# Attention and expert feed-forward in one kernel: the first loads in halves, their casts dealt out anew, and two attention tiles of the first batch turned by DMA

## The diff under test

It touches almost only the first batch, and does these things:

- wqkb is loaded first, then ctx of the first batch in two halves; xT of the first batch is loaded in two halves as well.
- The high parts of ctx are cast half by half, on DVE and ACT. The first projections go half by half, and the query of the first tile has a bank of its own, so that ACT no longer waits for DVE between the last two casts.
- The first energies stand ahead of the second projection, and `turn_first(0)` ahead of its low part. The four matmuls on zeros after it are gone.
- DVE casts its half of xT after the second maximum and the first reciprocal, and no longer ahead of them.
- Attention tiles 2 and 3 of the first batch are split by rows on ACT and DVE and turned by two DMA transposes in the queue, ahead of the loads of wup, the next xT and wdown.
- The mix takes columns 0 to 256 as one piece, then columns 256 to 384 of three row tiles, then their last 128 columns, then the fourth row tile.
- The gates of two tiles go ahead of the third expert product, and the low part of y of tile 2 goes ahead of a maximum of the next batch.

```diff
-            load_ctx(0)
             sp.dma_start(wqkb[:], WqkbT).then_inc(wqk_in, 16)
+
+            sp.dma_start(ctx_sb[0][:, 0, :], ctxT[0][:, 0, :]).then_inc(ctx_in[0], 16)
+            sp.dma_start(ctx_sb[0][:, 1, :], ctxT[0][:, 1, :]).then_inc(ctx0b_in, 16)
             load_ctx(1)
-            load_xT(0)
+            sp.dma_start(xT_sb[:, halves[0], :], xT[0][:, halves[0], :]).then_inc(xT_in, 16)
+            sp.dma_start(xT_sb[:, halves[1], :], xT[0][:, halves[1], :]).then_inc(xT0b_in, 16)
             load_x(0)
             sp.dma_start(wexpg[:], Wexpg).then_inc(wexp_in, 16)
+            for m in (2, 3):
+                sp.wait_ge(attn0_split, m - 1)
+                sp.dma_start_transpose(attnT[:, :, m * P:(m + 1) * P], attn[:, m, :]).then_inc(attnT0_in[m - 2], 16)
             sp.dma_start(wup[:], WupT).then_inc(wup_in, 16)
             load_xT(1)
             sp.dma_start(wdown[:], WdownT).then_inc(wdown_in, 16)
...
+        first_parts = ((1, slice(0, L), proj_bank(0, 1)), (0, slice(0, P), big[3]), (0, slice(P, L), proj_bank(0, 0)))
...
-            def mix_first(tiles):
-                pe.wait_ge(turned_split, KT)
-                for t in tiles:
-                    mix_product(t, slice(2 * P, D)).then_inc(mix_ready, 1)
+            def mix_first():
+
+                pe.wait_ge(attnT0_in[0], 16)
+                for t in (0, 1, 2):
+                    mix_product(t, slice(2 * P, 3 * P))
+                pe.wait_ge(attnT0_in[1], 16)
+                for t in (0, 1, 2):
+                    mix_product(t, slice(3 * P, D)).then_inc(mix_ready, 1)
+                mix_product(3, slice(2 * P, D)).then_inc(mix_ready, 1)
...
             project_first()
+            energies_first()
             project_second_high()
-            energies_first()
-            project_second_low()
             pe.wait_ge(constants_ready, 2)
             turn_first(0)
-
-            keep_warm(low(0), 4)
+            project_second_low()
...
-                mix_product(t, slice(0, P))
-            turn_first(2)
-            pe.wait_ge(turned_split, 2)
-            for t in range(LT):
-                mix_product(t, slice(P, 2 * P))
-                if t == 0:
-                    turn_first(3)
-            mix_first((0, 1, 2, 3))
+                mix_product(t, slice(0, 2 * P))
+            mix_first()
             turn_y_first(0)
             energies(1, (0, 1, 2))
             turn_y_first(1)
             energies(1, (3,))
-            expert(0, (0, 1, 2))
-            gates(0)
+            expert(0, (0, 1))
+            gates(0, (0, 1))
+            expert(0, (2,))
+            gates(0, (2, 3))
...
# ACT
+            def attn_high_first(m):
+                act.wait_ge(row_scale0_ready, m - 1)
+                nc.scalar.mul(attn[:, m, 0:D], ex[:, m, :], row_scale[:, 0, m:m + 1]).then_inc(attn0_hi_ready, 1)
...
             exps(0, 2)
+            turned_high(1)
+            attn_high_first(2)
             exps(0, 3)
-            turned_high(1)
-            normalize_first(2)
-            normalize_first(3)
+            attn_high_first(3)
             weight_round(wexp_scaled, 1, wexp_hi[:, 0, :], wexp[:, 0, :], wexp_hi_ready)
-            turned_high(2)
+            qk_high(1)
             weight_round(wexp_scaled, 2, wexp_hi[:, 1, :], wexp[:, 1, :], wexp_hi_ready)
-            turned_high(3)
-            qk_high(1)
             weight_round(wexp_scaled, KT, wexp_hi[:, halves[1], :], wexp[:, halves[1], :], wexp_hi_ready)
             weight_scale(wexp_in, wgate, wgate_scaled)
             weight_high(wup_in, wup_hi[:], wup[:], wup_hi_ready)
...
# DVE
             maxima(0, 0)
-            dve.wait_ge(xT_in, 16)
-            nc.vector.tensor_copy(xT_hi[:, halves[1], :], xT_sb[:, halves[1], :]).then_inc(xT0_hi_ready, 1)
             maxima(0, 1)
             inverse_first(0)
+            dve.wait_ge(xT0b_in, 16)
+            nc.vector.tensor_copy(xT_hi[:, halves[1], :], xT_sb[:, halves[1], :]).then_inc(xT0_hi_ready, 1)
             maxima(0, 2)
             inverse_first(1)
             turned_low(0)
             maxima(0, 3)
-            inverse_first(2)
-            inverse_first(3)
+            scale_first(2)
             turned_low(1)
-            statistics1(0, (0, 1, 2))
-            turned_low(2)
-            statistics1(0, (3,))
-            turned_low(3)
+            attn_low_first(2)
+            scale_first(3)
+            statistics1(0, (0,))
+            attn_low_first(3)
+            statistics1(0, (1, 2, 3))
             variance1(0)
...
-                    maxima(b + 1, 0)
-                    y_low(b, 2)
+                    if b == 0:
+                        y_low(b, 2)
+                        maxima(b + 1, 0)
+                    else:
+                        maxima(b + 1, 0)
+                        y_low(b, 2)
```

More of the change, by code:

```diff
@@ L116, in build @@
         ctx_in = [sem(f"ctx_in{i}") for i in range(2)]
+        ctx0b_in, xT0b_in = sem("ctx0b_in"), sem("xT0b_in")
         x_in, xT_in = sem("x_in"), sem("xT_in")
@@ L127, in build @@
         wdown_scaled, wdown_hi_ready, wdown_split = sem("wdown_scaled"), sem("wdown_hi_ready"), sem("wdown_split")
+        ctx0a_hi_ready, ctx0b_hi_ready, ctx1_hi_ready = (
+            sem("ctx0a_hi_ready"), sem("ctx0b_hi_ready"), sem("ctx1_hi_ready"))
         ctx_hi_ready, ctx_split = sem("ctx_hi_ready"), sem("ctx_split")
@@ L130, in build @@
         xT_hi_ready, xT_split = sem("xT_hi_ready"), sem("xT_split")
-        proj_ready = sem("proj_ready")
+        proj0_ready, proj_ready = sem("proj0_ready"), sem("proj_ready")
         qk0_hi_ready, qk0_split = sem("qk0_hi_ready"), sem("qk0_split")
@@ L137, in build @@
         row_inv_ready, row_scale_ready = sem("row_inv_ready"), sem("row_scale_ready")
+        row_scale0_ready = sem("row_scale0_ready")
         attn_ready, turned_ready = sem("attn_ready"), sem("turned_ready")
@@ L140, in build @@
         attn_hi_ready, attn_split = sem("attn_hi_ready"), sem("attn_split")
+        attn0_hi_ready, attn0_split = sem("attn0_hi_ready"), sem("attn0_split")
+        attnT0_in = [sem(f"attnT0_in{m}") for m in (2, 3)]
         attnT_in = sem("attnT_in")
@@ L212, in load_xT @@
             def load_xT(b):
-                if b >= 1:
-                    sp.wait_ge(xT_split, b * 2)
+                sp.wait_ge(xT_split, b * 2)
                 sp.dma_start(xT_sb[:], xT[b]).then_inc(xT_in, 16)
@@ L279, in project_second_high @@
             def project_second_high():
-                pe.wait_ge(ctx_hi_ready, 2)
+                pe.wait_ge(ctx1_hi_ready, 2)
                 for i in range(2):
@@ L283, in project_second_high @@
                         pe.matmul(proj_bank(1, i)[:], wqk_hi[:, c, i, :], ctx_hi[1][:, c, :], start=(c == 0), stop=False)
+                        pe.matmul(proj_bank(1, i)[:], wqk_lo[:, c, i, :], ctx_hi[1][:, c, :], start=False, stop=False)
             def project_second_low():
@@ L288, in project_second_low @@
                     for c in range(CT):
-                        pe.matmul(proj_bank(1, i)[:], wqk_hi[:, c, i, :], ctx_lo[1][:, c, :], start=False, stop=False)
-                        mm = pe.matmul(proj_bank(1, i)[:], wqk_lo[:, c, i, :], ctx_hi[1][:, c, :],
+                        mm = pe.matmul(proj_bank(1, i)[:], wqk_hi[:, c, i, :], ctx_lo[1][:, c, :],
                                        start=False, stop=(c == CT - 1))
@@ L298, in energies @@
                     if b == 1:
-                        pe.wait_ge(turned_split, KT)
+                        pe.wait_ge(turned_split, 2)
                     else:
@@ L306, in project_first, with hi_hi, lo_hi @@
             def project_first():
-                pe.wait_ge(ctx_hi_ready, 1)
+                def hi_hi(c):
+                    for i, cols, to in first_parts:
+                        pe.matmul(to[:, cols], wqk_hi[:, c, i, :], ctx_hi[0][:, c, cols], start=(c == 0), stop=False)
+                def lo_hi(c):
+                    for i, cols, to in first_parts:
+                        pe.matmul(to[:, cols], wqk_lo[:, c, i, :], ctx_hi[0][:, c, cols], start=False, stop=False)
+                pe.wait_ge(ctx0a_hi_ready, 1)
                 pe.wait_ge(wqk_hi_ready, 1)
-                for i in (1, 0):
-                    for c in range(CT):
-                        pe.matmul(proj_bank(0, i)[:], wqk_hi[:, c, i, :], ctx_hi[0][:, c, :], start=(c == 0), stop=False)
+                hi_hi(0)
                 pe.wait_ge(wqk_split, 1)
-                for i in (1, 0):
-                    for c in range(CT):
-                        pe.matmul(proj_bank(0, i)[:], wqk_lo[:, c, i, :], ctx_hi[0][:, c, :], start=False, stop=False)
-                pe.wait_ge(ctx_split, CT)
[L318 to L322, removed]
+                lo_hi(0)
+                pe.wait_ge(ctx0b_hi_ready, 1)
+                hi_hi(1)
+                lo_hi(1)
+                pe.wait_ge(ctx_split, 1)
+                for i, cols, to in first_parts:
```

(118 more changed lines are left out.)

## The program it belongs to

```python
# L0_xattn: teacher_logits = layernorm(x), teacher_features = ctx
query = ctx @ Wq.T + bq                    # 512 x 128
key = ctx @ Wk.T + bk
attention = softmax(query @ key.T)         # 512 x 512
x = x + layernorm(x) @ attention
# L0_ffn on y = layernorm(x)
logits = y @ W_gate.T                      # 8 experts, top 2
rw = softmax(top_k(logits, 2).values)
shared = relu(y @ W_up.T) @ W_down.T
x = x + shared + sum(rw) * (y @ W_expert)
```

## Where the time went without the edit

| what | value |
|---|---|
| median of three runs | 208.55 us |
| the profiled execution: its own time, its span | 208.41 us, 206.6 us |
| PE busy | 199.9 us (97% of the span) |
| DVE busy | 132.4 us (64%) |
| ACT busy | 88.9 us (43%) |
| POOL busy | 62.4 us (30%) |
| granted TensorE clock, all 40 slices | 9 (90% or more of full speed) |
| wup load: issued, time to landing | 3.54 us, 14.4 us |

### Its profile

One profiled execution on the slowest core, in us unless ns is written; L12 is line 12 of the kernel. 1 busy time (PEld: TensorE's weight loads), 2 busy tenths in 40 slices (PEclk: granted clock), 3 DMA queues, 4 the chain that ended last, 5 costly groups with the idle time before them and its releaser, 6 DMA issues.

```text
span 206.6 us, 3063 instructions
## 1 busy us (share of the span) xinstructions
PE 199.9 (97%) x1138; PEld 98.0 (47%) x1138; DVE 132.4 (64%) x303; ACT 88.9 (43%) x150; POOL 62.4 (30%) x66
## 2 busy tenths in 40 slices
PE   7988999999999999999999999999999999999994
PEld 2327984354444444454444444454444444544443
DVE  2695999989932588676842478875863693036322
ACT  3349967779600253847700072856600541044000
POOL 1279596918860122000680021000460321000000
PEclk9999999999999999999999999999999999999999
DMA  5997400599172122599053113398002059300022
GB/s 193 378 427 276 205 2 3 105 320 164 26 254 102 51 54 51 105 302 206 2 201 149 57 37 68 69 266 174 5 0 102 0 103 103 103 0 0 3 102 102
DMA packets 32223, 25.12 MB, mean 122 GB/s; under 512 B 27984, under 2 KB 28240, under 8 KB 30800
## 3 DMA queue, kind: packets, MB, share of 16 engines
q1 hardware_dynamic: 32208, 24.93, 43.3%
HBM read 13.91 MB, written 4.19 MB: 88 GB/s over the span
## 4 chain that ended last, share of the span: by engine, by line
PE 83%; DVE 11%; ACT 2%; DMA 2%; issue 1%; ACTq 0%; DVEq 0%
PE big L266 26%; PE big L268 26%; PE big L267 26%; PE big L437 2%; DMA yT<-y_hl 2%; DVE stats L749 1%; DVE x L746 1%; DVE attnT L714 1%; DVE row_max L695 1%; DVE stats L727 1%; DVE xT_hi L834 1%; PE big L404 1%; DVE qk_lo L682 1%; PE big L406 1%; ACT qk_hi L525 1%; DVE yT L766 1%
## 5 line engine op out<-in xcount | busy, mean ns | idle before, releaser
L563 ACT ACTIVATE x<-x,neg_mean 128x512 f32<-128x512 f32 x16 | 11.5, 719 | 54.0 <-DVE neg_mean L755 54.0
L927 POOL TENSOR_TENSOR xT_lo<-xT_sb,xT_hi 128x1024 f16<-128x1024 f32 x8 | 16.9, 2131 | 37.9 <-ACT xT_hi L517 37.2
L939 POOL TENSOR_TENSOR rstd<-var,minus_half 128x1 f32<-128x1 f32 x16 | 10.7, 668 | 53.8 <-DVE neg_mean L755 53.8
L266 PE MATMUL big<-attnT,xT_hi 128*128 128x512 f16 (+2 forms) x88 | 26.7, 316 | 0.0
L267 PE MATMUL big<-attnT,xT_hi 128*128 128x512 f16 (+2 forms) x88 | 26.7, 316 | 0.0
L268 PE MATMUL big<-attnT,xT_lo 128*128 128x512 f16 (+2 forms) x88 | 26.7, 316 | 0.0
L816 DVE SCALAR_TENSOR_TENSOR base<-big,base 128x512 f32<-128x512 f32 (+1 forms) x17 | 11.2, 660 | 24.2 <-PE big L268 24.2
L267 PE MATMUL big<-wdown_lo,hT_hi 128*128 128x512 f16 (+1 forms) x68 | 24.9, 366 | 0.0
L268 PE MATMUL big<-wdown_hi,hT_lo 128*128 128x512 f16 (+1 forms) x68 | 24.9, 366 | 0.0
L266 PE MATMUL big<-wdown_hi,hT_hi 128*128 128x512 f16 (+1 forms) x68 | 24.9, 366 | 0.0
L266 PE MATMUL big<-wexp_hi,yT 128*128 128x512 f16 x64 | 24.3, 379 | 0.4 <-DMA yT<-y_hl 0.4
(11 more groups left out here) (128 smaller groups left out, 341.2 us busy)
## 6 DMA issues: line engine op xcount, KB each, us to landing
xT_sb<-in_xT SPq DMA_DIRECT2D x4, 1024.0 KB, 4.9
x_sb<-in_x SPq DMA_DIRECT2D x4, 1024.0 KB, 5.7
out<-base SPq DMA_DIRECT2D x15, 256.0 KB, 2.4
ctx_sb<-in_ctxT SPq DMA_DIRECT2D x4, 512.0 KB, 6.4
wexpg<-in_Wexpg SPq DMA_DIRECT2D x1, 1040.0 KB, 12.5
wup<-in_WupT SPq DMA_DIRECT2D x1, 1024.0 KB, 14.4
wdown<-in_WdownT SPq DMA_DIRECT2D x1, 1024.0 KB, 8.2
wqkb<-in_WqkbT SPq DMA_DIRECT2D x1, 257.0 KB, 3.6
```

What stands on the lines that cost most here:

```text
L266: pe.matmul(bank_out, lhs_hi(k), rhs_hi(k), start=(k == 0), stop=False)
L563: nc.scalar.activation(x2[:, t, :], x2[:, t, :], ACT.Identity, bias=neg_mean2[:, b, t:t + 1]).then_inc(x2_centred, 1)
L927: nc.gpsimd.tensor_tensor(xT_lo[:, half, :], xT_sb[:, half, :], xT_hi[:, half, :], ALU.subtract).then_inc(xT_split, 1)
L939: nc.gpsimd.tensor_tensor(rstd2[:, b, t:t + 1], var2[:, b, t:t + 1], minus_half[:, 0:1], ALU.pow).then_inc(rstd2_ready, 1)
```

## On the chip

Change in run time: +1.1%.

The changed kernel took 210.94 us (median of six runs, 209.94 to 211.75) against 208.56 us for the kernel before (six runs, 208.46 to 208.72). The ratio is 1.0109, with a 95% interval of 1.0074 to 1.0144: slower by 1.1%, where a gain of 1.0 us was forecast. The profiled execution took 210.44 us; its span is 208.6 us, 2.0 us more than before.

A forecast was written before the change was run, and what follows sets the result against it. TensorE, busy 97% of the span, could save only idle time and dispensable work in the first 40 us. At best 1.8 us, less 0.5 to 1 us for wup, gave about 1.0 us: 207.5 us, 8 in 10 for 206.5 to 209.2.

The forecast's parts named there:

- the late load of wup: First batch: wup issued at about 22 us, landing at 26 to 27 us, delays y's first normalization; gives back 0.5 to 1 us.
- The first residual add 1.1 us earlier: First batch, VectorE: the first residual add was put at 25.2 us, 1.1 us earlier than 26.28 us.
- The first turn: First attention tile on TensorE: expected near 13.5 us instead of 16.13 us, with the cast no longer before the reciprocal.
- y's low part ahead of a maximum: VectorE: putting y's low part ahead of a maximum (0.61 us, 0.76 with scaling) was worth up to 0.7 us more.
- The four matmuls on zeros and the two turns: TensorE, first batch: removed work of 1.03 us and about 0.45 us per turn, mostly lost again to waits.
- the forecast's strongest way to the other side: TensorE at 14 to 18 us: clock halves, wup's wait adds, about 210.0 us; chance of slower overall 0.18.
- the moved cast: VectorE's cast of xT, moved behind the reciprocal: expected to end near 15 us, with the mix starting about 2 us earlier.

## Looking back

### Why the prediction was wrong

**The main cause is the late load of wup.** The change puts this load behind two DMA transposes in SyncE's queue. It is issued at 23.44 us and not at 3.54 us, because SyncE waits for the attention tiles ahead of it. It lands at 28.86 us. ScalarE stands still 2.44 us for it, casts it in 1.91 us, and only then normalizes y, so TensorE idles 3.42 us and turns the first tile of y at 32.33 us, 2.3 us later than before. With this one load put back ahead of the transposes, and all else as changed, the kernel took 208.44 us, and the kernel before 208.39 us beside it (ratio 0.9994, 0.9967 to 1.0021). In the other direction, delaying the same load in the kernel before by one wait (and with it the two loads behind it, which stayed late when wup alone was put back in front) made it 1.8 us slower (210.20 us, ratio 1.0084).

**The forecast had this mechanism and mis-sized it.** It said that wup would be issued at about 22 us and land at 26 to 27 us, that the first normalization of y would start at 28.5 to 29 us, and that this gives back 0.5 to 1 us. Measured were 23.44, 28.86 and 30.80 us, and the late load cost 2.4 us (ratio 1.0109 with it late, 0.9994 with it back in front), the fall of the clock told below included. That term alone is 1.4 to 1.9 us larger than forecast and turns the forecast gain of 1.0 us into a loss. The fourth attention tile is split at 21.99 us, but its transpose then holds SyncE for another 1.30 us (the one before it took 1.84 us), for which the forecast has no term; and the load took 5.42 us from issue to landing, where it allowed 4 to 5 us, while the DMA engines were nearly full (their share was 0.89 from 25 to 30 us). The start of y's normalization is landing plus 1.9 us, so every microsecond by which it landed past about 26.2 us counted in full: with the load back in front the normalization starts at 28.13 us.

The Trainium skill, "DMA: Bandwidth & Descriptors", section "Anatomy of one DMA — SWDGE (gpsimd) path", says that DMA engines do not wait on semaphores: the wait happens on the issuing sequencer before dispatch. This trace agrees for loads issued by SyncE: the mean DMA share is 0.01 from 15 to 20 us, while three loads of 1 MB stand behind SyncE's wait for the attention tile.

**The second cost of that wait is the clock, and it was expected in the wrong place.** The forecast feared that the clock would fall at 14 to 18 us, with the four matmuls on zeros gone. It stayed at 1.00 there. It fell behind the new idle time instead. In 8 of 12 runs of the changed kernel the mean clock was 0.992 or less. In the one of these that was profiled, TensorE did no matmul from 28.85 to 32.09 us, resumed at full clock, and then worked at half of it, the 1.2 GHz level, from about 33.5 to 36.9 us. From the first turn of y to the first expert matmul it took 5.20 us (32.09 to 37.29), against 3.84 us (32.33 to 36.17) in a run whose clock held: 1.4 us more. With twelve matmuls on zeros in the idle time, all six runs kept 0.998 or more, and the ratio was 1.0077. The repeated runs of the changed kernel, five of six with the fall, had 1.0148, on another chip. That the idle time brings the fall is therefore likely and not shown by two kernels side by side. The eight runs with the fall took 210.88 to 212.75 us (median 211.50), the four without it 209.94 to 210.65 us (median 210.23): a run without the fall still lies 1.4 us or more above the kernel before, and the late load explains that by itself. Not all of the spread is the clock, for the kernel with wup back in front spreads over 1.2 us (207.73 to 208.96) with a clock of 0.999 or 1.000.

The Trainium skill, "TensorE: Matmul & The Clock Gate", section "Why this matters for your kernels", advises against long idle gaps between bursts of matmuls, as they bring the engine back to half clock. This case agrees in part: the fall came in two runs of three of this kernel, and of the two profiled ones it came behind 3.24 us of idle time and not behind 3.42 us.

**The first residual add 1.1 us earlier, the largest gain of the forecast: this term was not there.** The start of the first batch did improve. The first turn came at 14.97 us and not at 16.13 us (13.5 us was forecast, but the normalized tile was ready only at 14.29 us, and the second projection's high part then held TensorE), and the mix at 16.35 us and not at 17.54 us. But the residual add came at 26.45 us against 26.28 us. Two engines hold it. GpSimd scales the expert weights from 19.02 to 25.22 us, 2.4 us later than before, as its low part of the second ctx starts at 11.82 us and no longer at 8.93 us; only then does it compute the reciprocal root. And the mix finishes its first row tile at the same time, since it goes over three row tiles with columns 256 to 384 before it turns to the last 128 of the first. With wup back in front and most of the scaling left out, the root was ready 1.1 us earlier, the residual add stayed at 26.20 us, now behind the mix, and the time at 208.56 us. The forecast priced the waits of TensorE and not these two chains.

**y's low part ahead of a maximum, worth up to 0.7 us: it gave nothing, and more likely cost.** With wup back in front VectorE reached it 0.47 us before ScalarE had the high part. The tile behind it then came 0.5 us later, and TensorE waited 0.5 us for that tile's transpose. With wup loaded first and the old order put back on VectorE and ScalarE, the kernel took 207.92 us (ratio 0.9976, 0.9965 to 0.9988), against 208.44 us (0.9994, 0.9967 to 1.0021) with the new order on another chip. A gain of 0.7 us is excluded; the size of the loss, and which engine's order makes it, are not settled.

**What is left.** The four matmuls on zeros and the two turns did leave TensorE, whose busy time fell by 1.4 us. As the residual add came no earlier, and with wup in front it is the residual chain that sets when y is ready, that work was only turned into idle time ahead of the first turn of y: 1.30 us with wup back in front, 0.1 us before. The fall of the clock that was the forecast's strongest way to the other side did come, but behind the wait for wup and not at 14 to 18 us, so that its 210.0 us is near the measured 210.94 us partly by luck. The best arrangement run, with the load and the order of y put back, gains 0.4 us (208.33 us for the kernel before beside it). How much a mix that finishes its first row tile earlier would add was not tried.

### What to carry to other kernels

When waiting work is put into a queue, look at everything behind it: a DMA that waits delays every load after it, and an engine that takes its work in order passes the delay on to work that doesn't need the load. For each load behind the wait, add to its time of issue the time that it takes to land when the DMA engines are full, and compare the sum with the first instruction that reads it, not with the last use. Freed TensorE work counts only up to the next point where another chain, here the residual adds on VectorE, decides; and a new idle time is worth a look at the granted clock behind it: here 3.24 us of it were followed by 1.4 us more lost to half clock.

### What the runs showed of the hardware

A cast to float16 on VectorE, 128 x 1024, took 0.69 us while GpSimd was idle (at 4.13 and 8.08 us in the kernel before). The same shape took 2.34 us there at 12.04 us, and 1.19 us at 13.45 us in the changed kernel. In both of the longer ones GpSimd was in the middle of a subtraction of two tensors, and the cast ended about half a microsecond after it. GpSimd of the kernel before, and of the changed kernel (timelines):

```profile
11.69 2.13 POOL L927 TENSOR_TENSOR xT_lo<-xT_sb,xT_hi 128x1024 f16<-128x1024 f32 x1 [0.49 <-ACT xT_hi L517]
```
```profile
11.82 2.27 POOL L976 TENSOR_TENSOR ctx_lo<-ctx_sb,ctx_hi 128x512 f16<-128x512 f32 x2 [10.31 <-DVE ctx_hi L883]
```

The subtractions end at 13.82 and 14.09 us, the casts at 14.38 and 14.64 us. It looks as if the cast makes little progress while GpSimd works on such an operation. VectorE's maxima beside such subtractions kept their time: 0.68 us at 14.29 us before, 0.69 us at 12.58 us in the changed kernel. No run tests this by itself, and why it is so stays open. The forecast counted the moved cast to end near 15 us; it ended at 14.64 us, since it shrank by 1.1 us just by being moved.
